# P of units 8 to 11 transposed by transfers, six places for P and for its transposition, and residual tiles asked for every four half steps

**Profiler page.** How to read it: one execution, slowest core, us unless ns; L and a number is a source line. 1 busy time by engine, 2 the same in 40 slices (tenths; PEclk the granted TensorE clock), 3 DMA queues, 4 the chain that set the end, 5 groups by cost and what they waited for, 6 DMA issues and landing times.

```text
span 732.4 us, 12329 instructions; the slowest of 8 cores (730.7 to 732.4 us)
## 1 busy us (share of the span) xinstructions
PE 721.7 (99%) x3826; PEld 334.4 (46%) x3826; DVE 333.0 (45%) x701; ACT 302.4 (41%) x793; POOL 214.3 (29%) x396
## 2 busy tenths in 40 slices
PE   8999999999999999999999999999999999999996
PEld 3655444444444444444444444444444444444443
DVE  2577667767776772440002343442000000787775
ACT  6677757776776574233335112121343432000001
POOL 9345776666566866022022000003000000000000
PEclk9999999999999999999999999999999999999999
DMA  8999995698789999539678544535930000343542
GB/s 154 168 171 196 200 161 103 174 186 162 140 160 178 171 211 180 104 88 216 125 106 125 173 143 145 173 140 151 164 63 1 1 0 1 116 165 127 169 150 110
DMA packets 103984, 100.12 MB, mean 137 GB/s; under 512 B 75632, under 2 KB 75888, under 8 KB 103920
## 3 DMA queue, kind: packets, MB, share of 16 engines
q1 hardware_dynamic: 88800, 69.70, 38.2%
q0 software_dynamic: 14832, 28.84, 26.4%
q10 hardware_dynamic: 288, 0.79, 0.4%
HBM read 85.15 MB, written 25.17 MB: 151 GB/s over the span
## 4 chain that ended last, share of the span: by engine, by line
PE 93%; DMA 4%; POOL 1%; ACT 1%; issue 0%; DVE 0%; DVEq 0%; ACTq 0%; SPq 0%; POOLq 0%
PE b_ps L463 37%; PE sc_ps L463 32%; PE tr_ps L463 13%; PE av_ps L463 10%; DMA wqkvT<-wqk 3%; DMA pts<-pex 1%; PE tr_ps L627 1%; ACT pex L902 0%; POOL pex L404 0%; POOL wqkvT L343 0%; POOL wqkvT L347 0%; POOL wqkvT L355 0%; POOL xT L339 0%; ACT xring L881 0%; ACT vtok L929 0%
## 5 line engine op out<-in xcount | busy, mean ns | idle before, releaser
L463 PE MATMUL sc_ps<-x1T,w1h 128*128 128x512 bf16 x1024 | 223.3, 379 | 0.0
L463 PEld LDWEIGHTS sc_ps<-x1T,w1h 128*128 128x128 bf16 x1024 | 99.8, 98 | 120.7 <-issue 1.3
L404 POOL TENSOR_SCALAR pex<-pex,rr 128x256 bf16<-128x256 bf16 x256 | 117.2, 475 | 92.4 <-DVE rr L977 92.1
L902 ACT ACTIVATE pex<-sc_ps,nm 128x256 bf16<-128x256 f32 x256 | 118.2, 483 | 62.8 <-DVE nm L1012 61.5
L463 PE MATMUL b_ps<-xT,wqkvT 128*128 128x512 bf16 x320 | 75.6, 379 | 1.3 <-DMA wqkvT<-wqk 1.2
L897 ACT ACTIVATE hT<-sc_ps,cst_sb 128x512 bf16<-128x512 f32 x64 | 43.5, 687 | 73.0 <-PE sc_ps L463 73.0
L463 PE MATMUL b_ps<-woT,aoT 128*128 128x512 bf16 x256 | 60.1, 379 | 0.0
L463 PE MATMUL b_ps<-wqkvT,xT 128*128 128x512 bf16 (+2 forms) x288 | 58.9, 349 | 0.1
L463 PE MATMUL b_ps<-w2h,hT 128*128 128x512 bf16 x256 | 56.6, 379 | 0.0
L902 ACT ACTIVATION_READ_ACCUMULATOR pex<-sc_ps,nm 128x1 f32 x256 | 55.1, 215 | 0.0
L1119 DVE SCALAR_TENSOR_TENSOR xres<-tr_ps,p,xres 128x512 f32<-128x512 f32 x4 | 3.0, 746 | 113.2 <-PE tr_ps L463 113.2
(11 more groups left out here) (133 smaller groups left out, 818.5 us busy)
## 6 DMA issues: line engine op xcount, KB each, us to landing
z1d<-xring SPq DMA_DIRECT2D x18, 512.0 KB, 3.4
w1h<-w POOLq DMA_DIRECT2D x32, 256.0 KB, 5.7
w2h<-w POOLq DMA_DIRECT2D x32, 256.0 KB, 18.4
xres<-z1d SPq DMA_DIRECT2D x16, 512.0 KB, 4.1
xring<-z1d SPq DMA_DIRECT2D x16, 512.0 KB, 4.0
z1d<-xres SPq DMA_DIRECT2D x14, 512.0 KB, 2.9
xring<-x SPq DMA_DIRECT2D x10, 512.0 KB, 4.9
wqkvT<-wqk POOLq DMA_DIRECT2D x16, 256.0 KB, 27.3
```

The lines of the kernel that those rows point to most:

```text
L404: k = e.tensor_scalar(q, q, rr[:, (u % 2) * 4 + j:(u % 2) * 4 + j + 1], 1.0, ALU.mult, ALU.mult)
L463: return e.matmul(out, lhsT, rhs, start=start, stop=stop, skip_group_check=True)
L902: return e.activation(pex[:, (u % 4) * 1024 + j * 256:(u % 4) * 1024 + j * 256 + 256], sc_ps[:, (u % 2) * 1024 + j * 256:(u % 2) * 1024 + ...
```

**Starting point.**

| what | value |
|---|---|
| time, median of 3 runs | 735.85 us |
| the profiled execution: its own time, its span | 733.9 us, 732.4 us |
| spans of the eight cores | 730.7 to 732.4 us |
| TensorE busy in the span | 721.7 us (99%) |
| VectorE, ScalarE, GpSimd busy | 333.0, 302.4, 214.3 us |
| granted TensorE clock, mean | 0.998 |
| DMA engines busy, first 6 slices of 18.3 us | 0.8, then 0.9 or more |
| moved in the first 6 slices | 154, 168, 171, 196, 200, 161 GB/s |
| transposing transfers of P | 52, median 4.4 us to landing |

**Computes.**

```python
# x: (8, 2048, 1024) float32; 16 heads of 64; 8 chunks of 256 tokens
q, k, v = heads(split(x @ Wqkv.T))
scores = einsum("bhnqd,bhnkd->bhnqk", qc, kc) / 8 * lam   # within a chunk; lam by key position
attn = softmax(scores)
x = layernorm(x + einsum("bhnqk,bhnkd->bhnqd", attn, vc) @ Wout.T + bout)
p = softmax(x @ Wr.T)[:, 7]
x = layernorm(x + (gelu(x @ W1[7] + b1[7]) @ W2[7] + b2[7]) * p)
```

**Patch.** Units 8 to 11 go to the transposing transfer (`U_DMA` 12 to 8), so that TensorE transposes units 0 to 7 alone; the Q tiles go through the bank of the transposes from tile 6 on in place of 8. P has six places in `pex` in place of four, and its transposition six in `pts` in place of eight. The product of units 8 and 9 moves from half step 14 to 16, that of 10 and 11 from 15 to 18, and the copies of their results from ScalarE to VectorE. The six first residual tiles are asked for in half steps 12, 16, ..., 32, and the bias row with the first of them. Of the last output tile VectorE normalises 640 columns and ScalarE 384, in place of 512 each.

```diff
@@ -32,7 +32,7 @@
     "h_mm", "gelu", "y_mm", "z2", "rt_mm", "rt_sb", "rtt_mm", "rsm", "rex", "p7", "nmr",
-    "x1t0", "x1t1", "pt0", "pt1", "pt2", "pt3", "x1id", "xb2", "bn2", "mv2", "lnv2", "rs2", "nrm2",
+    "x1t0", "x1t1", "pt0", "pt1", "pt2", "pt3", "pt4", "pt5", "x1id", "xb2", "bn2", "mv2", "lnv2", "rs2", "nrm2",
 ) + tuple(f"wq{j}" for j in range(8)) + tuple(f"wk{j}" for j in range(8)) \
@@ -41,8 +41,8 @@
-U_DMA = 12
-Q_TR = 8
+U_DMA = 8
+Q_TR = 6
 WO_HS = [23 + 2 * w for w in range(16)] + [55, 57, 59, 61, 63, 64, 65, 66]
@@ -93,7 +93,7 @@
-    return u % 4, 16 * ((u - U_DMA) // 4 + 1)
+    return u % 6, 16 * ((u - U_DMA) // 6 + 1)
@@ -158,8 +158,8 @@
     vtok = at("vtok", [128, 4096], BF16, offset=a_h + 24576)
-    pex = at("pex", [128, 4096], BF16, offset=a_w2)
-    pts = at("pts", [128, 8192], BF16, offset=a_w2 + 8192)
+    pex = at("pex", [128, 6144], BF16, offset=a_w2)
+    pts = at("pts", [128, 6144], BF16, offset=a_w2 + 12288)
     lams = at("lams", [128, 1024], F32, offset=a_w2 + 24576)
@@ -236,17 +236,17 @@
                 x1_dma(e, X1_BY_HS[i])
-            if i in (10, 12, 14, 16, 18, 20):
-                if i == 10:
+            if i in (12, 16, 20, 24, 28, 32):
+                if i == 12:
                     e.wait_ge(sem["x0c"], 2)
                     e.dma_start(cst[:, :], cst_d.ap()).then_inc(sem["cst"], 16)
-                if i == 14:
+                if i == 12:
                     e.dma_start(bbc[:, :], bass.AP(bout_d, 0, [[0, 128], [1, 1024]])).then_inc(sem["bout_in"], 16)
-                xa_load(e, i // 2 - 5)
+                xa_load(e, i // 4 - 3)
             if i in LOADS_BY_HS and LOADS_BY_HS[i] < 15:
@@ -269,7 +269,7 @@
         e.wait_ge(sem["nrm2"], 31)
-        e.dma_start(bass.AP(out_d, 15 * 128 * 1024, [[1024, 128], [1, 512]]), zf(15, 0)).then_inc(sem["out3"], 16)
+        e.dma_start(bass.AP(out_d, 15 * 128 * 1024, [[1024, 128], [1, 640]]), zf(15)[:, 0:640]).then_inc(sem["out3"], 16)
         for n in range(4):
@@ -301,9 +301,9 @@
         e.wait_ge(sem["psc"], u + 1)
-        e.wait_ge(sem["av_mm"], (u - 8) // 2 + 1)
-        e.dma_start_transpose(ap(pts, 8192, 128, 0, (u % 8) * 1024, (128, 8), (1, 128)),
-                              pex[:, (u % 4) * 1024:(u % 4) * 1024 + 1024]).then_inc(sem[f"pt{b}"], 16)
+        e.wait_ge(sem["av_mm"], (u - 6) // 2 + 1)
+        e.dma_start_transpose(ap(pts, 6144, 128, 0, (u % 6) * 1024, (128, 8), (1, 128)),
+                              pex[:, (u % 6) * 1024:(u % 6) * 1024 + 1024]).then_inc(sem[f"pt{b}"], 16)
@@ -400,7 +400,7 @@
                 for j in range(4):
-                    q = pex[:, (u % 4) * 1024 + j * 256:(u % 4) * 1024 + j * 256 + 256]
+                    q = pex[:, (u % 6) * 1024 + j * 256:(u % 6) * 1024 + j * 256 + 256]
                     k = e.tensor_scalar(q, q, rr[:, (u % 2) * 4 + j:(u % 2) * 4 + j + 1], 1.0, ALU.mult, ALU.mult)
@@ -622,7 +622,7 @@
                     for qb in range(2):
-                        o = (u % 4) * 1024 + (hh * 2 + qb) * 256 + kb * 128
+                        o = (u % 6) * 1024 + (hh * 2 + qb) * 256 + kb * 128
                         d = (hh * 4 + qb * 2 + kb) * 128
@@ -643,7 +643,7 @@
                         i = mm(ap(av_ps, 512, 64, 64 * hh, c * 256, (1, 256)), vtok[:, o:o + 64],
-                               ap(pts, 8192, 128, 0, (2 * g + c) % 8 * 1024 + hh * 512 + kb * 128, (256, 2), (1, 128)),
+                               ap(pts, 6144, 128, 0, (2 * g + c) % 6 * 1024 + hh * 512 + kb * 128, (256, 2), (1, 128)),
                                kb == 0, kb == 1)
@@ -726,8 +726,6 @@
                 av_pair((i - 8) // 2)
-            if i == 14:
-                av_pair(4)
             first = odd and i < 64 and i not in WO_BY_HS
@@ -746,7 +744,7 @@
                 wo_unit(w)
-            if 0 <= u - 2 < U_DMA and (u - 2) % 2 and i != 13:
+            if 0 <= u - 2 < U_DMA and (u - 2) % 2:
                 av_pair((u - 2) // 2)
@@ -805,19 +803,17 @@
                 e.wait_ge(sem["mx"], u // 2 * 3 + (3 if u % 2 else 1))
-                if u >= U_DMA + 4:
-                    b, v = pt_at(u - 4)
+                if u >= U_DMA + 6:
+                    b, v = pt_at(u - 6)
                     e.wait_ge(sem[f"pt{b}"], v)
-                elif u >= 4:
-                    e.wait_ge(sem["tr_mm"], TR_AT[("t", u - 4)])
+                elif u >= 6:
+                    e.wait_ge(sem["tr_mm"], TR_AT[("t", u - 6)])
                 if u >= 2:
                 rstd_rows(e, LN1_BY_HS[i])
-            if i == 14:
-                av_out(e, 4)
             if odd and 0 <= u < NU:
@@ -878,9 +874,9 @@
         e.wait_ge(sem["nmr_l"], 1)
-        e.activation(zf(15, 1), zf(15, 1), AF.Identity, bias=nmr[:, 0:1], scale=rs2[:, 1:2]).then_inc(sem["nrm_l"], 1)
+        e.activation(zf(15)[:, 640:1024], zf(15)[:, 640:1024], AF.Identity, bias=nmr[:, 0:1], scale=rs2[:, 1:2]).then_inc(sem["nrm_l"], 1)
         e.wait_ge(sem["nrm_l"], 1)
-        e.dma_start(bass.AP(out_d, 15 * 128 * 1024 + 512, [[1024, 128], [1, 512]]), zf(15, 1)).then_inc(sem["out_l"], 16)
+        e.dma_start(bass.AP(out_d, 15 * 128 * 1024 + 640, [[1024, 128], [1, 384]]), zf(15)[:, 640:1024]).then_inc(sem["out_l"], 16)
@@ -899,7 +895,7 @@
         b = (u % 2) * 4 + j
-        return e.activation(pex[:, (u % 4) * 1024 + j * 256:(u % 4) * 1024 + j * 256 + 256],
+        return e.activation(pex[:, (u % 6) * 1024 + j * 256:(u % 6) * 1024 + j * 256 + 256],
                             sc_ps[:, (u % 2) * 1024 + j * 256:(u % 2) * 1024 + j * 256 + 256], AF.Exp,
@@ -998,9 +994,9 @@
         e.wait_ge(sem["tr_mm"], TR_AT[("t", v)])
-        if v >= 8:
-            e.wait_ge(sem["av_mm"], (v - 8) // 2 + 1)
-        e.tensor_copy(pts[:, (v % 8) * 1024:(v % 8) * 1024 + 1024], tr_ps[:, :]).then_inc(sem["tr_out"], 1)
+        if v >= 6:
+            e.wait_ge(sem["av_mm"], (v - 6) // 2 + 1)
+        e.tensor_copy(pts[:, (v % 6) * 1024:(v % 6) * 1024 + 1024], tr_ps[:, :]).then_inc(sem["tr_out"], 1)
@@ -1152,7 +1148,7 @@
         e.tensor_scalar(nr, m[:, 0:1], r, -1.0, ALU.mult, ALU.mult).then_inc(sem["nmr_l"], 1)
-        e.tensor_scalar(zf(15, 0), zf(15, 0), m[:, 0:1], r, ALU.subtract, ALU.mult).then_inc(sem["nrm2"], 1)
+        e.tensor_scalar(zf(15)[:, 0:640], zf(15)[:, 0:640], m[:, 0:1], r, ALU.subtract, ALU.mult).then_inc(sem["nrm2"], 1)
```

**Outcome.** Run time stayed within half a per cent, up by 0.48%.

The changed kernel is slower: the ratio to the kernel before is 1.0048, 95% interval 1.0034 to 1.0061, so 3.5 us more (2.5 to 4.5 us) than the 735.5 us that the kernel before took over eight executions. Its executions that enter the comparison took 738.1, 738.6 and 739.4 us; the other five of eight, disturbed ones that put the plain median at 764.4 us, are left out of it.

A forecast was written before the change was run, and what follows sets the result against it. TensorE, busy 721.7 us of the 732.4 us span, was taken to bound the kernel where the change acts. 1.8 + 0.2 + 0.1 = 2.1 us off 735.85 gave 733.7 us, 8 times in 10 within 732.8 to 735.2 us.

The forecast's parts named there:

- four units' transposes: TensorE's transposes of units 8 to 11, removed: one unit holds the chain for 0.45 us, so four give 1.8 us.
- the sum: All gains added: 1.8 us of transposes, 0.2 us of a lost wait, 0.1 us at the end, 2.1 us together.
- A transfer takes 7.21 us: Unit 9, scaled by 59.45 us, lands at 66.7 us; its product comes at 68.9 us, 2.2 us to spare.
- A landing 2 us late costs 2 us: For units 10 and 11: landing at 77.9 us, product due at 75.4 us, TensorE waits 2.5 us, time 736.2 us.
- the adverse case: Units 10 and 11 queue behind 1.05 MB of other loads, land at 77.9 us; TensorE waits 2.5 us, time 736.2 us.
- The strongest way to the other side: Units 10 and 11 queue 5.4 us behind bias and first residual tile; TensorE waits 2.5 us, time 736.2 us.
- The lost wait for a place: Unit 16's exponentials no longer wait for unit 12's transfer; the scores behind held TensorE 0.58 us on some cores: 0.2 us.
- the tail: At the kernel's end ScalarE's half row of 0.81 us shrinks to 384 columns: about 0.1 us gained.

**Why the prediction was wrong.**

It forecast 733.7 us, a gain of 2.1 us, and the kernel became 3.5 us slower (ratio 1.0048, 1.0034 to 1.0061), outside its range. The main cause: the transfers of units 8 and 9 run while the 2 MB of output weights are still coming in, so they take 12.6 to 14.8 us in place of 3 to 4 us, and TensorE waits for them 3.1 to 4.3 us on every core, then works 1.6 to 3.0 us longer at a lower clock. With these weight loads left out, the same changed kernel took 732.8 us beside 735.3 us, while the kernel before stayed at 735.3 us without them. So the four transfers are worth a gain of 2.5 us by themselves, and meeting the weights costs about 6 us (the ratios 1.0048 and 0.9966 apart).

**TensorE bounds this stretch, and four units' transposes are worth 1.8 us.** This held. The transposes left TensorE's timeline at that size. With the weight loads left out on both sides the change brings 735.3 - 732.8 = 2.5 us, near the 2.1 us of the sum.

**A transfer takes 7.21 us and unit 9's lands at 66.7 us, 2.2 us before its product.** This is the step that failed. The 7.21 us came from a transfer handed over at 72.67 us, when the last weight loads were landing, while the first of the new ones was handed over at 57 to 59 us, some 13 us before the last weights landed. There unit 9's transfer took 13.86 us from the hand-over on the slowest core, the second hand-over waited 1.7 us for the first, and it landed at 74.3 us: TensorE waited 4.3 us for it in place of having 2.2 us to spare. That the DMA engines were full was written down, but a duration from another stretch was used, and the engines' busy share could not show the difference (1.05 to 1.11 where the transfers took 14 us, 0.96 to 1.21 where one took 7.21 us). With the weights out of the way both transfers landed within 4.0 us.

**A landing 2 us late costs 2 us.** Implied by the adverse case, and not so. TensorE's clock fell from 1.00 to 0.50 around the end of the idle 3.1 to 4.3 us, and the work behind it took 1.6 to 1.7 us longer on six cores, 2.8 and 3.0 us on the other two. A wait thus cost more than itself. Yet keeping the clock up won nothing back: with 3.0 us of filler products it stayed at 1.00 and the time at 738.7 us, since TensorE then reached the next late transfer sooner and waited there, 2.6 us on the slowest core.

**The strongest way to the other side: units 10 and 11 wait behind the bias and the first residual tile, 736.2 us.** Right that a late transfer would turn the sign, wrong in which. The transfers of units 8 and 9 went ahead of bias and residual tile and were late by themselves; with the weights left out, bias and residual tile stayed in front of units 10 and 11, which landed after 5.7 to 8.7 us, and TensorE waited at most 0.5 us for a transfer on any core.

**The lost wait for a place and the tail, 0.3 us.** Too small to see. With the transposes back on TensorE and the rest of the change kept, the ratio is 0.9999 (0.9983 to 1.0014). The last activation did shrink from 0.81 to 0.71 us. The place matters the other way: when the products were made to read earlier units, so that they waited for no late transfer, the exponentials of the slowest core waited 6.5 us for the places that the late transfers still read, and the time stayed at 738.7 us, though the mean span of the eight cores fell from 735.0 to 733.1 us.

How the two streams hinder each other is not shown in full. The Trainium skill, page "DMA: Bandwidth & Descriptors", section "Queues, rings and completion order", says that each DMA engine takes turns packet by packet between the queues that have work for it. The traces agree in so far as transfers from SyncE's queue slow down beside loads from GpSimd's: two hand-overs took 3.0 us with the engines at 0.25 and 10.3 us with them full of weights, and the transfers of units 8 and 9 landed in 3 to 4 or in 13 to 15 us. Whether turns between queues or the bytes alone do it stays open, for no run changed one without the other. Nor was it tried to move units 10 and 11 alone.

**What to carry to other kernels.**

Before work moves from a compute engine to a transfer, take the transfer's duration from the very stretch where it will run, with the loads that are in flight there; this case's transposing transfer took 3 to 4 us where the DMA share had been 0.2 to 0.4, 6 to 9 us behind 1 MB of bias and residual tile, and 13 to 15 us beside 2 MB of weights. A busy share near 1 did not tell a transfer of 7 us from one of 14 us. List everything that waits for its landing, the reader of its target and the writer of its source, since freeing one of the two brought the slowest core, and so the time, nothing here. A load moved out of the way is only a gain if it meets no other transfer of that kind: asking for the same weights later made the kernel 3% slower.

**What the runs showed of the hardware.**

- Handing over a transposing transfer is not cheap for SyncE when the DMA engines are full: the second of two held it for 7.9 to 8.8 us, and everything behind it in SyncE's order, the bias and residual loads, with it. Where the DMA share was 0.2 to 0.4 (55 to 60 us) two took 3.0 to 3.8 us together, and with 1 MB of bias and residual tile in front the second of the next two took 3.5 to 5.7 us.
- A transfer that is handed over quickly can still land late: unit 8's was handed over in 1.7 us and landed after 14.8 us on the slowest core.
- With an idle time of 3.1 to 4.3 us TensorE's clock was granted at 0.50 here, for 3.4 to 6.8 us by core; 14 filler products in that gap kept it at 1.00 there.
- The stall that a late transfer causes moved on the slowest core rather than vanished: from the product to the scores behind the exponentials when the product stopped waiting, and from half step 16 to 18 when the idle time was filled or the weights were postponed.
